# Layer 0 of a graph kernel: query rows, sums and turned sums for two chunks at once, and sums added four chunks later

## What was changed

TensorE makes the query rows of two chunks by one step (`make_q`), ScalarE copies them by one instruction (`keep_q`), copies the sums of two chunks by one instruction (`keep_sums`), and TensorE turns both (`turn_sums`). The spreading counts up a semaphore of its own (`spread`), which VectorE and the loading queue wait for in place of `turned`. VectorE adds the sums of chunk c after it has valued chunk c + 4; before, it was after chunk c + 1. The projections, one-hot matrices, gathers and their order on GpSimd are unchanged.

```diff
-        sums_out, turned = sem("sums_out"), sem("spread_and_turned")
+        sums_out, turned, spread = sem("sums_out"), sem("sums_turned"), sem("spread_out")
...
-        ps_own = ps("ps_own", [P, CE])[:, 0:D]
+        ps_own = ps("ps_own", [P, CE])[:, 0:2 * D].rearrange("p (b d) -> p b d", d=D)
...
-                sp.wait_ge(turned, c + 1)
+                sp.wait_ge(spread, c + 1)
...
             def make_q(c, u):
-                pe.wait_ge(window_in[u % 4], landed(c, u % 4, 16, 4))
+                for i in range(2):
+                    pe.wait_ge(window_in[u % 4 + i], landed(c + i, u % 4 + i, 16, 4))
                 if not (isinstance(c, int) and c == 0):
                     pe.wait_ge(q_kept, c)
-                for half in range(2):
-                    mm = nc.tensor.matmul(ps_own[at(half, W)], xw[:, u % 4], m["w"][:, WQ], start=True, stop=True)
-                mm.then_inc(q_made, 1)
+                for i in range(2):
+                    for half in range(2):
+                        mm = nc.tensor.matmul(ps_own[at(half, W), i], xw[:, u % 4 + i], m["w"][:, WQ], start=True, stop=True)
+                mm.then_inc(q_made, 2)
 
             def spread_out(c, u, first=False):
                 b = u % 2
...
                     for half in range(2):
                         mm = nc.tensor.matmul(ps_q[:, b, half, at(j, D)], hott[at(half, W), b, at(j, P)], qw[at(half, W), u % 4],
                                               start=True, stop=True)
-                if first:
-                    mm.then_inc(turned, 1)
+                mm.then_inc(spread, 1)
 
             def sum_up(c, u):
                 b = u % 2
                 pe.wait_ge(hot_ready, c + 1)
                 pe.wait_ge(valued, c + 1)
-                pe.wait_ge(sums_out, c - 1 + LEAD)
+                if b == 0:
+                    pe.wait_ge(sums_out, c + LEAD)
                 for j in range(K // 2):
                     for half in range(2):
                         mm = nc.tensor.matmul(ps_sum[at(half, W), b, 0:D + H], hot[:, u % 4, half * 2 + j], kv[:, u, half * 2 + j, D:ROW0],
                                               start=(j == 0), stop=(j == K // 2 - 1))
                 mm.then_inc(summed, 1)
 
-            def turn_sums(c, u):
-                b = u % 2
-                pe.wait_ge(sums_out, c + 1 + LEAD)
+            def turn_sums(c):
+                pe.wait_ge(sums_out, c + 2 + LEAD)
                 pe.wait_ge(added, c + LEAD)
-                nc.tensor.matmul(ps_turn[:, b, 0:W], sums[:, b, 0:D], halves[:], start=True, stop=True)
-                nc.tensor.matmul(ps_turn[0:H, b, W:2 * W], sums[:, b, D:D + H], halves[:],
-                                 start=True, stop=True).then_inc(turned, 1)
-
-            for c in range(3):
-                make_q(c, c)
+                for b in range(2):
+                    nc.tensor.matmul(ps_turn[:, b, 0:W], sums[:, b, 0:D], halves[:], start=True, stop=True)
+                    mm = nc.tensor.matmul(ps_turn[0:H, b, W:2 * W], sums[:, b, D:D + H], halves[:], start=True, stop=True)
+                mm.then_inc(turned, 2)
+
+            make_q(0, 0)
+            make_q(2, 2)
             pe.wait_ge(halves_made, 1)
             spread_out(0, 0, True)
             spread_out(1, 1, True)
+            for c in range(2):
+                sum_up(c, c)
+                spread_out(c + 2, c + 2)
+            make_q(4, 4)
 
             def body(c, u, peeled):
-                sum_up(c, u)
-                if not (peeled and c + 3 >= NC):
-                    make_q(c + 3, (u + 3) % U)
-                if not (peeled and c + 2 >= NC):
-                    spread_out(c + 2, (u + 2) % U)
-                turn_sums(c, u)
-            over_chunks(pe, body, NC, U)
+                sum_up(c + 2, (u + 2) % U)
+                if not (peeled and c + 4 >= NC):
+                    spread_out(c + 4, (u + 4) % U)
+                if u % 2 == 1:
+                    if not (peeled and c + 5 >= NC):
+                        make_q(c + 5, (u + 5) % U)
+                    turn_sums(c - 1)
+            over_chunks(pe, body, NC - 2, U)
+            turn_sums(NC - 2)
...
-            def keep_sums(c, u):
-                b = u % 2
-                act.wait_ge(summed, c + 1 + LEAD)
-                act.wait_ge(turned, c - 1 + LEAD)
-                nc.scalar.copy(sums[:, b], ps_sum[:, b, 0:D + H]).then_inc(sums_out, 1)
+            def keep_sums(c):
+                act.wait_ge(summed, c + 2 + LEAD)
+                act.wait_ge(turned, c + LEAD)
+                nc.scalar.copy(sums[:], ps_sum[:]).then_inc(sums_out, 2)
 
             def weigh(c, u):
                 act.wait_ge(scored, c + 1)
...
                 nc.scalar.activation(ps_weights, scores, ACT.Exp).then_inc(weighed, 1)
 
             def keep_q(c, u):
-                act.wait_ge(q_made, c + 1)
-                nc.scalar.copy(qw[:, u % 4], ps_own).then_inc(q_kept, 1)
-            for c in range(3):
-                keep_q(c, c)
-            weigh(0, 0)
+                act.wait_ge(q_made, c + 2)
+                nc.scalar.copy(qw[:, at(u % 4 // 2, 2)], ps_own).then_inc(q_kept, 2)
+
+            keep_q(0, 0)
+            for c in range(2):
+                weigh(c, c)
+                if c == 0:
+                    keep_q(2, 2)
 
             def body(c, u, peeled):
-                keep_sums(c, u)
-                if not (peeled and c + 1 >= NC):
-                    weigh(c + 1, (u + 1) % U)
-                if not (peeled and c + 3 >= NC):
-                    keep_q(c + 3, (u + 3) % U)
-            over_chunks(act, body, NC, U)
+                weigh(c + 2, (u + 2) % U)
+                if u % 2 == 0:
+                    if not (peeled and c + 4 >= NC):
+                        keep_q(c + 4, (u + 4) % U)
+                    keep_sums(c)
+            over_chunks(act, body, NC - 2, U)
+            keep_sums(NC - 2)
...
-                dve.wait_ge(turned, c + 1)
+                dve.wait_ge(spread, c + 1)
...
             attend(0, 0)
             one_hot_turned(2, 2)
             value(0, 0)
+            for c in range(1, 4):
+                attend(c, c)
+                one_hot(c + 2, c + 2)
+                one_hot_turned(c + 2, c + 2)
+                value(c, c)
             dve.wait_ge(clear, 1 + len(CLEAR_PIECES))
 
             def body(c, u, peeled):
                 if u == 0:
                     load_bases(dve, m, bases, c)
-                if not (peeled and c + 1 >= NC):
-                    attend(c + 1, (u + 1) % U)
-                if not (peeled and c + 3 >= NC):
-                    one_hot(c + 3, (u + 3) % U)
-                    one_hot_turned(c + 3, (u + 3) % U)
-                if not (peeled and c + 1 >= NC):
-                    value(c + 1, (u + 1) % U)
+                attend(c + 4, (u + 4) % U)
+                if not (peeled and c + 6 >= NC):
+                    one_hot(c + 6, (u + 6) % U)
+                    one_hot_turned(c + 6, (u + 6) % U)
+                value(c + 4, (u + 4) % U)
                 add_up(c, u)
-            over_chunks(dve, body, NC, U)
+            over_chunks(dve, body, NC - 4, U)
+            for c in range(NC - 4, NC):
+                add_up(c, c % U)
```

More of the change, by code:

```diff
@@ L439, in _ @@
         def _(pe):
-            lead(pe, [summed], LEAD)
+            lead(pe, [summed, turned], LEAD)
             wkv = m["w"][:, WK:WV + 1, :].rearrange("p a d -> p (a d)")
```

## What the kernel has to compute

```python
Q, K, V = x @ WQ, x @ WK, x @ WV            # 12500 x 128, 8 heads of 16
Eh = edge_attr @ WE                         # 212500 x 128
score = K[src] * Q[dst] / sqrt(16) * Eh
score = exp(clip(score.sum(-1, keepdims=True), -5.0, 5.0))
msg = V[src] * score
wV = segment_sum(msg, dst); Z = segment_sum(score, dst)
h_attn = wV / (Z + 1e-6)
```

## Where the time went without the edit

| what | value |
|---|---|
| time, median of 3 | 4540.9 us (4537.95 to 4540.95) |
| the profiled execution's own time | 4541.97 us |
| its span in the profile | 4540.0 us |
| TensorE matmul, busy | 3452.2 us (76%) |
| VectorE busy | 3239.3 us (71%) |
| ScalarE busy | 1187.2 us (26%) |
| GpSimd busy | 3296.3 us (73%) |
| layer 0's gathers from the table | 86.7 to 2141 us |

### Profiler output for the unedited kernel

The page is one execution under the profiler, slowest core; times in us unless marked ns, Lnnn a source line. Parts: engine busy times, 40 slices in busy tenths (PEclk is TensorE's granted clock), DMA queues, the critical chain, the costliest instruction groups (busy, mean ns, idle before and its releaser), DMA issues. The chain is left out here.

```text
span 4540.0 us, 84480 instructions
## 1 busy us (share of the span) xinstructions
PE 3452.2 (76%) x20688; PEld 2756.0 (61%) x20689; DVE 3239.3 (71%) x9521; ACT 1187.2 (26%) x4823; POOL 3296.3 (73%) x3449
## 2 busy tenths in 40 slices
PE   7777777777777777777889777777777777777778
PEld 6665566666656666665567555655556555555555
DVE  5988788787877887877558666666666666666657
ACT  4111111111111111111234333333333333333335
POOL 5777777777777777776567777777777777777753
PEclk9988888888888888888685555555555555555559
DMA  7666666666666666665352222222222222222224
GB/s 278 201 188 193 192 189 189 187 191 195 189 190 188 187 192 192 189 189 160 101 187 61 61 61 61 59 61 61 61 60 59 60 61 60 61 59 60 61 59 160
DMA packets 433062, 591.89 MB, mean 130 GB/s; under 512 B 210922, under 2 KB 291124, under 8 KB 430884
## 3 DMA queue, kind: packets, MB, share of 16 engines
q0 software_dynamic: 132496, 328.61, 27.4%
q1 hardware_dynamic: 298676, 255.27, 19.0%
q10 hardware_dynamic: 1840, 7.43, 0.4%
HBM read 556.09 MB, written 33.98 MB: 130 GB/s over the span
## 5 line engine op out<-in xcount | busy, mean ns | idle before, releaser
L1183 POOL DMA_INDIRECT xg<-xl_table,idx x1661 | 1592.7, 959 | 511.6 <-issue 498.0
L422 POOL DMA_INDIRECT kv_g<-kv_table,idx x1637 | 1555.5, 950 | 527.9 <-issue 497.2
L1242 PEld LDWEIGHTS ps_sum<-pw,xg 128*128 128x128 f32 x3312 | 737.5, 328 | 162.5 <-DVE pws L1383 162.5
L1242 PE MATMUL ps_sum<-pw,xg 128*128 128x64 f32 x3312 | 815.2, 428 | 2.1
L1228 PE MATMUL ps_tops<-ident,top 128*64 128x128 f32 x832 | 285.9, 447 | 539.5 <-DVE top L1355 539.1
L517 PE MATMUL ps_sum<-kv_g,hot 128*64 128x136 f32 x3328 | 326.2, 320 | 424.4 <-DVE hot L651 338.3
L500 PE MATMUL ps_pair<-w,eat 128*128 128x128 f32 x3328 | 610.5, 340 | 0.0
L1341 DVE SCALAR_TENSOR_TENSOR ps_lg<-raw 128x256 f32<-128x256 f32 x416 | 185.9, 447 | 589.2 <-ACT raw L1289 581.3
L1289 ACT ACTIVATE raw<-adw,xg 128x64 f32<-128x64 f32 x1664 | 440.7, 336 | 552.4 <-DMA xg<-xl_table,idx 551.8
L500 PEld LDWEIGHTS ps_pair<-w,eat 128*128 128x128 f32 x3328 | 518.0, 238 | 91.6 <-issue 91.5
L517 PEld LDWEIGHTS ps_sum<-kv_g,hot 128*64 128x64 f32 x3328 | 212.8, 151 | 487.6 <-DVE hot L651 426.8
(11 more groups left out here) (181 smaller groups left out, 5236.2 us busy)
## 6 DMA issues: line engine op xcount, KB each, us to landing
eat<-in_edges SPq DMA_DIRECT2D x416, 256.0 KB
local<-local_table SPq DMA_DIRECT2D x832, 64.0 KB
xg<-xl_table,idx POOLq DMA_INDIRECT x1661, 2.5
kv_g<-kv_table,idx POOLq DMA_INDIRECT x1637
xw<-in_xt SPq DMA_DIRECT2D x416, 32.0 KB
adw<-ad_row SPq DMA_DIRECT2D x416, 32.0 KB, 4.9
kv_table<-kv_out SPq DMA_DIRECT2D x25, 512.0 KB, 5.7
xl_table<-xl SPq DMA_DIRECT2D x25, 264.0 KB, 2.7
```

The lines of the kernel that those rows point to most:

```text
L422: nc.gpsimd.indirect_dma_start(out=kv[:, u, k, 0:2 * D], out_offset=None, in_=m["kv_table"], in_offset=bass.IndirectOffsetOnAxis(ap=idx[:, ...
L1183: nc.gpsimd.indirect_dma_start(out=xg[:, u, k], out_offset=None, in_=m["xl_table"], in_offset=bass.IndirectOffsetOnAxis(ap=idx[:, u // B, ...
L1242: nc.tensor.matmul(sums_at(c, b)[:, 0:W], xg[:, u, k, 0:D], pw[:, b, k], start=(k == 0), stop=(k == tiles - 1))
```

## Expected

GpSimd's gathers were taken to bound layer 0's loop at 5.02 us a chunk, unchanged by the edit. Only the drain added time: 4540.9 + 2.6 = 4543.5 us, range 4539.5 to 4547.5.

## On the chip

New time over old: 1.0013, so close to no change.

Over 37 runs each, the changed kernel took 4545.31 us (4540.97 to 4549.71) and the kernel before 4539.66 us (4535.26 to 4544.15). The ratio is 1.0013, with a 95% interval of 1.0007 to 1.0018: some 5.7 us slower, by the interval 3 to 8 us.

What follows compares the result with a forecast made beforehand.

Steps and rivals of the forecast that it cites:

- the drain: End of layer 0's loop: two more turns, a longer copy and four additions in two pairs, 2.6 us more.
- GpSimd sets the pace of the loop: Layer 0's loop: four gathers of 1.254 us make 5.02 us a chunk, unchanged, so nothing gained.
- the later sums and the slightly tighter hand-offs: Layer 0's loop: the sum a gather needs comes at most a microsecond or two later, against several chunks' reserve.
- The prediction's way to a clearly slower time: Layer 0's loop: TensorE waits for the later window, turns late; 0.1 us a chunk, about 4582 us; slower chance 0.05.
- The mis-sized term: End of layer 0: two more turns behind the last sum, about 0.7 us each.
- the chance: Whole kernel's time: 0.02 faster, 0.93 within 0.2%, 0.05 slower.

## Looking back

### Why the prediction was nearly right, and what it mis-sized

**The main cause.** The changed kernel handles the sums of two chunks in one step and adds them four chunks late. That made the kernel 5.7 us slower (4539.66 to 4545.31 us, ratio 1.0013, interval 1.0007 to 1.0018) because the end of layer 0's loop became longer, while the loop kept its pace. The drain, from the start of the last gather to the end of the last addition, took 11.63 us in the kernel before, and in the changed one 16.38 and, in a second trace, 15.72 us. With the old distance of one chunk put back for the last twelve chunks, and the paired loop kept for the others, the drain was 11.61 us and the kernel 2.0 us over the kernel before (interval -0.9 to 7.3 us), with the unedited change at 5.0 us on the same chip (2.3 to 10.5 us). With the last turning step of the changed kernel repeated six times, 11.2 us more work in the drain, it was 17.0 us over (12.3 to 24.6). So time in the drain comes through about one to one, and the 4.1 to 4.8 us that it grew by make up most of the 5.0 to 5.7. What putting the old distance back regained in time was 3.0 us; the 2.0 us that were left are within their interval of nothing, and whether the paired loop itself costs a microsecond or two stays open. A first attempt to undo the drain, in the last four chunks only, missed: its one trace, of its slowest execution, has a drain of 17.4 us, its median was 2.7 us over the kernel before (-0.5 to 7.7), and it shows nothing either way.

**Right: GpSimd sets the pace of the loop.** The prediction took 1.254 us a gather and 5.02 us a chunk from the page, and said that nothing done for the other engines would be gained. After the change the gathers had 1556.4 us of work (1555.5 before) and 527.1 us of idle time (527.9), and 399 were issued in a stretch of 500 us where it had been 400. ScalarE's work there fell from 78.53 to 69.12 us, and it bought nothing. With a fourth of the gathers replaced by plain transfers of fixed rows from another queue, so that a fourth of the rows were the wrong ones, the kernel before went from 4554.9 to 4241.4 us, which shows that GpSimd was the limit and that the others could go at 4.21 us a chunk. The Trainium skill, Perfetto Trace Analysis, section "DMA Optimizations", says that where the generation of descriptors limits, spreading transfers over the engines that can issue them may help. The fall in time when another queue issues a fourth of the transfers agrees with it; what GpSimd does within the 0.95 us of a gather no trace here shows. The section "Optimizing Scalar/DVE Operations" of the same page of the Trainium skill says that grouping operations into larger ones can improve throughput "if the engine is saturated". The runs agree: a copy of two sums took 386 ns against twice 273 ns, but on an engine that was busy 16% of the time, and no time was won.

**Right: the later sums and the slightly tighter hand-offs do not reach GpSimd.** GpSimd's waits for a sum rose from 1.5 to 4.9 us, in pieces of at most 0.3 us that replaced its own gap between two gathers; both kinds together were 498.7 us before and after. The prediction's way to a clearly slower time, that query rows made for two chunks at once would hold TensorE back until a chunk took 0.1 us longer, some 41 us in all, did not happen: the first and the last gather started 2053.3 us apart before and 2054.1 and 2051.5 us apart in the two traces of the change.

**Right in kind, too small: the drain.** The prediction priced the stretch from the last sum's start on at 2.6 us more: two further turns of 0.7 us, a longer copy, and four additions in two pairs. Both traces of the change show 4.1 us more (2.96 to 7.06 us). The 7.06 us are: 1.10 us until the first pair of turns may start behind the last sum, 2.08 us for that pair and its hand-over, 1.06 us for two additions and the hand-over back, which the second pair of turns waits for, 2.04 us for that second pair and its hand-over, and 0.78 us for the last two additions. The 2.96 us before were 1.54 us for the last sum and its copy, 1.13 us for one sum's turns and the hand-over, and 0.29 us for one addition. So the turns take 3.0 us more (1.13 to 4.12) and the additions 1.5 us more (0.29 to 1.84), and 0.4 us come back, because the copy, though longer, now runs beside the additions.

The mis-sized term is the turns, 1.4 us in the prediction and 3.0 measured. Two things are wrong with it. The count: behind the last sum TensorE now turns four sums where it had turned one, the two of the pair before and the two of the last pair, so three more and not two. The price: the 0.7 us go back to a row of 0.43 us, taken some 6 us ahead of the last sum at the higher clock, and one of 0.38 us from the end. In the drain TensorE was granted its lower clock, 0.50, the first part of a sum's turns took 0.69 us there, and each further sum cost 0.94 us. The order is a strict zigzag, turns, additions, turns, additions: TensorE's last turns wait until the pair before has been added (1.20 us), so that two sums already made don't help each other. In the first trace the last sum also started 0.65 us later behind the last gather than before (9.32 and 8.67 us); in the second it did not (8.66 us), so this is no regular part of the cost.

**Right: the chance.** The prediction gave 0.93 to a change of under 0.2%, and 4539.5 to 4547.5 us as the range. It came to 0.13% and 4545.3 us, against a forecast of 4543.5. The kernel before, at 4539.66 us over 37 runs, was 1.2 us below the 4540.9 us of the three runs that the forecast started from, which hid part of the miss: the change cost 5.65 us where 2.6 had been forecast, less than half of it. That the forecast of the time came within 1.8 us owes 1.2 us to this luck; the range would have held without it, at 4546.5 us.

**Where the gain of the pairing went.** It was not merely hidden by GpSimd. With a fourth of the gathers replaced in both kernels the changed one took 4276.4 us and the one before 4241.4, in one run each, 35 us apart; the times of one full kernel stray by some 9 us. 25.5 us of that came in the loop, 0.06 us a chunk. From 600 to 1600 us VectorE waited for the turned sums 33.9 us where it had been 24.7, and over layer 0 GpSimd waited for sums 242.5 us where it had been 138.2. VectorE's waits together grew by less than 1% of that stretch and the pace fell by 1.5%, so they are not the whole account. A further row points at the pairing: in 99 cases TensorE could begin a sum only when the paired copy of the two sums before was done, 60.4 us in all, where in the lightened kernel before it never waited for that copy. There are two buffers for sums; with single copies one could be filled while the other was emptied, and a paired copy empties both at once. That this is what costs the 0.06 us is likely and was not tested.

### What to carry to other kernels

Before grouping work or adding distance between the stages of a pipeline, look which engine has no waits but its own issue. If that one is not touched and the others keep time to spare, expect the fill and the drain to change and not the pace, and greater distance to lengthen the drain. Price the drain step by step: count the steps that now stand behind the last one of the loop, take each step's duration from rows of the drain itself, at the clock that was granted there, add each hand-over, and see who waits for whom. Paired steps in a cycle of copy, turn and add run one after the other at the end, where in the loop they overlap. Going back to single steps at the old distance for the last twelve chunks restored the old drain here; doing it for the last four did not.

### What the runs showed that I had not expected

- With a fourth of the gathers replaced by plain transfers, so that GpSimd no longer hides it, the change costs 0.06 us a chunk (1745.5 against 1720.0 us for 409 chunks, one run each), though it has 25% fewer instructions on ScalarE and TensorE was granted a higher clock, 1.00 against 0.96.
- TensorE's granted clock over layer 0's loop rose with the change from 0.85 to 0.88 between 1000 and 1500 us with the same matmuls, and the time did not follow; GpSimd, which sets the pace, waited for TensorE 4.9 us in all.
- Single profiled executions can hide an effect wholly: in the traced pair layer 0 ended 5.6 us later, the first gather of layer 1 started 3.0 us later (2297.8 and 2300.8), and the last one 0.2 us later (4395.4 and 4395.6). That looked as if the loss were given back, but 11.2 us of added work in the drain came through to the time about in full, and the median of 37 kept the loss.
